# An early PSUM bank for expert 1's first chunk, x2's transpose copied on DVE, and another DVE order at the last expert

## The chip, the cores and the metric

One Trainium2 chip; the same program runs on 8 cores, each on its own 512 tokens, with no traffic between the cores. The metric is the device time in microseconds (us) of the slowest core. Engines: PE (TensorE), ACT (ScalarE), DVE (VectorE), POOL (GpSimd), SP (which only issues transfers). PE writes into PSUM, eight banks of 128 x 512 fp32, which ACT and DVE read.

## The reference

A transformer block with adaptive layer norm, attention and a dense mixture of 8 experts of which each token takes its best two. The part that the change touches, with `x` the residual after attention:

```
h = layernorm(x) * (1 + cb) + sb
logits = h @ Wr + br                                  # [tokens, 8]
weights = softmax(where(logits >= second_largest, logits, -inf))
g = gelu(h @ W1[e] + b1[e])                           # every expert e, 128 -> 512
y = sum over e of weights[:, e] * (g @ W2[e] + b2[e]) # 512 -> 128
out = x + gb * y
```

## The kernel before

**Tiles.** Everything after the attention lies transposed: 128 features by 512 tokens. The hidden width of 512 is cut into four chunks `j` of 128. `HALF` is 256 tokens. Expert 0 works in two token halves; experts 1 to 7 take all 512 tokens at once.

**Split operands.** A matmul operand is kept as a rounded fp32r part and the rest: `whi`/`wlo` for weights, `h2hi`/`h2lo` for the input, `sphi`/`splo` for the gelu output `gel`. So each product is three matmuls. `up(e)` makes chunk `j` in bank `ps_u[j]` (L384, L385, L388), ACT's `gelu` (L520) takes it to `gel`, ACT rounds two chunks at a time (`round_units`, L531), DVE subtracts (`rest_units`, L737), and `down(e)` (L416 to L418) contracts the four chunks into one output bank. A call of `up` or `down` over 512 tokens is 12 matmuls of 128x512. DVE then applies the token weight (`gate(e)`, L743) and adds to the accumulator `acc` (`add(e)`, L754). `gel`, `sphi` and `splo` have two buffers, by `e % 2`.

**Banks.** `ps_u` is banks 5, 6, 7, 0 for chunks 0 to 3; `up(e)` chunk `j` waits until ACT has read that bank for the expert before. `ps_o` is banks 1 to 4. Bank 3 holds the transpose of the residual (`ps_x2T`, L367), which ACT copies to `acc` (L558) after expert 2; `down(2)`, which writes bank 3, waits for that. Bank 2 held the second attention transpose and first gets an expert's output in `down(1)`.

**Order.** Each engine runs its list in the order written, and waits for counting semaphores. PE's order around expert 1 is: transposes of the second half of the normalised input (L285), `up_first(0, 1)` and `up_second(0, 1)` (expert 0, second token half), `logits(1)` (L373), `up(1)`, `down(0)` for both halves, `turn_gates()` (L379, transposes of the token weights, which wait for DVE's `wgt`, L801), `up(2)`, `down(1)`, and from there `up(e + 1)`, `down(e)`. ACT's order is gelus of expert 0's first half, rounding of them, gelus of the second half, `gelu(1, 0)`, the tanh of the router (L545, waits for DVE's `dlt`), and the other gelus of expert 1. DVE's order there is `split_input(1)` (L701), `rest_units(0, 0)`, the router up to `keep` (L773 to L782), `round_units(0, 1)` (L728), `rest_units(0, 1)`, the router down to `wgt`.

**The end.** `down(7)` is cut by token halves and by pairs of chunks: 12 matmuls of 128x256 for chunks 0 and 1, then 12 for chunks 2 and 3, the latter waiting for `rest_units(7, 1)`. DVE gates and finishes each half (L850, L856), and SP sends it out.

Of the kernel before, what the change touches and what calls it, by code (L numbers as in the profile page):

```python
# [20 lines left out]
def adaln_block(nc, first, x, wm_first, k, late, w, gates, out):  # L21
# [12 lines left out]
    E, _, HW = w.shape  # L34
# [22 lines left out]
    with ExitStack() as ctx:  # L57
# [91 lines left out]
        ps_x2T = ps[3]  # L149
        ps_x = ps[4]  # L150
        ps_u = ps_s
        ps_o = (ps[1], ps[2], ps[3], ps[4])
        NO = len(ps_o)
        ps_last = (ps_o[(E - 1) % NO], ps_o[E % NO])
# [48 lines left out]
        with nc.Block() as block:  # L203
# [74 lines left out]
            def _(pe):  # L278
# [108 lines left out]
                def up_rest(e, j, c):  # L387
                    pe.matmul(ps_u[j][:, c], whi[:, e, tile(j)], h2lo[:, c], start=False, stop=True).then_inc(s["u_ready"], 1)  # L388

                def up_first(e, h):  # L390

                    wait_low(pe, e, 0)
                    for j in range(HC):
                        if h == 1:
                            pe.wait_ge(s["gel_ready"], chunks_up_to(e, j, h) - HC)
                        up_rounded(e, j, half(h))

                def up_second(e, h):
                    pe.wait_ge(s["h2_split"], h + 1)
                    for j in range(HC):  # L400
                        up_rest(e, j, half(h))

                def up(e):
                    wait_low(pe, e, 0)
                    for j in range(HC):
                        pe.wait_ge(s["gel_ready"], chunks_up_to(e, j) - HC)
                        up_rounded(e, j, slice(0, GT))
                        up_rest(e, j, slice(0, GT))
# [18 lines left out]
                logits(0)  # L427
                up_second(0, 0)
                turn_input2(1)
                pe.wait_ge(s["h2_hi"], 2)  # L430
                up_first(0, 1)
                up_second(0, 1)
                logits(1)
                up(1)
                down(0, ps_o[0], half(0), part=0)
                down(0, ps_o[0], half(1), part=1).then_inc(s["o_ready"], 1)
                turn_gates()
# [18 lines left out]
            @block.scalar  # L456
            def _(act):
                act.dma_start(x_sb[:, :, :], x).then_inc(x_in, 16)

                def table(func, at):  # L460
                    act.activation(warm[:, at:at + 1], mhalf[:, 0:1], func)

                act.wait_ge(s["zeroed"], 1)
                table(ACT.Exp, 0)
                act.wait_ge(first_in, 16)
                act.activation(sil[:, 0:1], c_col, ACT.Exp, scale=-1.0).then_inc(s["cexp"], 1)


                def hi_w_part(e, part):
                    act.wait_ge(w_in[e], 16)  # L470
                    c = slice(part * H, (part + 1) * H)
                    act.activation(whi[:, e, c], wraw[:, e, c], ACT.Copy).then_inc(s["w_hi_one"], 1)

                def hi_w(e):
                    act.wait_ge(w_in[e], 16)
                    act.activation(whi[:, e, :], wraw[:, e, :], ACT.Copy).then_inc(s["w_hi_act"], 1)  # L476


                act.wait_ge(s["kraw_ps"], 1)
                act.activation(kraw[:, :], ps_k[:, :], ACT.Copy).then_inc(s["kraw_ready"], 1)  # L480
                act.wait_ge(s["mod_ready"], 1)
                for h in range(2):
                    act.wait_ge(s["ht_ps"], h + 1)
                    act.activation(ht[:, half(h)], ps_ht[h][:, 0:HALF], ACT.Identity, bias=mod[:, SA:SA + 1],
                                   scale=mod[:, CA:CA + 1]).then_inc(s["ht_ready"], 1)

                def exps(t):
                    act.wait_ge(s["nmax_ready"], t + 1)
                    act.activation(probs[:, t, :], ps_s[t][:, :], ACT.Exp, bias=nmax[:, t:t + 1],
                                   accum_out=rsum[:, t:t + 1]).then_inc(s["exp_done"], 1)  # L490

                def probs_T(t):
                    act.wait_ge(s["pt_ps"], t + 1)
                    act.activation(pt[:, t, :], ps_pt[t % 2][:, :], ACT.Copy).then_inc(s["pt_ready"], 1)  # L494

                exps(0)
                exps(1)
                probs_T(0)
                exps(2)
                probs_T(1)  # L500
                exps(3)
                hi_w_part(1, 0)
                probs_T(2)
                probs_T(3)
                table(ACT.Gelu, 1)
                hi_w_part(1, 1)

                def input2_T(h):
                    act.wait_ge(s["h2_ps"], h + 1)
                    act.wait_ge(s["mod2_ready"], 1)  # L510
                    act.activation(h2hi[:, half(h)], ps_h2[h][:, 0:HALF], ACT.Identity, bias=mod[:, SB:SB + 1],
                                   scale=mod[:, CB:CB + 1]).then_inc(s["h2_hi"], 1)

                def gelu(e, j, h=None):
                    act.wait_ge(s["u_ready"], chunks_up_to(e, j, h))
                    if e >= EARLY:
                        act.wait_ge(s["sp_ready"], split_count(e - 2, 1 if e - 2 < EARLY else j // HB))
                    n = e * HC + j
                    c = slice(0, GT) if h is None else half(h)
                    act.activation(gel[:, e % 2, j, c], ps_u[j][:, c], ACT.Gelu,  # L520
                                   bias=b1c[:, n:n + 1]).then_inc(s["gel_ready"], 1)


                def round_units(e, part):
                    if e < EARLY:
                        act.wait_ge(s["gel_ready"], chunks_up_to(e, HC - 1, part))
                    else:
                        act.wait_ge(s["gel_ready"], chunks_up_to(e, (part + 1) * HB - 1))
                    if e > 1:
                        act.wait_ge(s["o_ready"], e - 1)  # L530
                    act.activation(split_part(sphi, e, part), split_part(gel, e, part), ACT.Copy).then_inc(s["sp_hi_act"], 1)  # L531

                input2_T(0)
                hi_w(2)
                act.wait_ge(late_in, 16)
                gelu(0, 0, 0)
                input2_T(1)
                for j in range(1, HC):
                    gelu(0, j, 0)
                round_units(0, 0)  # L540
                for j in range(HC):
                    gelu(0, j, 1)
                gelu(1, 0)
                act.wait_ge(s["dlt_ready"], 1)
                act.activation(th[:, :, :], dlt[:, :, :], ACT.Tanh, scale=0.5).then_inc(s["th_ready"], 1)  # L545
                for j in range(1, HC):
                    gelu(1, j)
                round_units(1, 0)
                round_units(1, 1)
                hi_w(3)  # L550
                gelu(2, 0)
                gelu(2, 1)
                round_units(2, 0)
                gelu(2, 2)
                gelu(2, 3)
                round_units(2, 1)
                act.wait_ge(s["x2T_ps"], 2)
                act.activation(acc[:, :], ps_x2T[:, :], ACT.Copy).then_inc(s["acc_ready"], 1)  # L558
                hi_w(4)
                for e in range(3, E):  # L560
                    for j in range(HC):
                        gelu(e, j)
                        if j % HB == HB - 1:
                            round_units(e, j // HB)

            @block.vector
            def _(dve):
# [156 lines left out]


                def round_units(e, part):
                    dve.wait_ge(s["gel_ready"], chunks_up_to(e, HC - 1, part))
                    dve.tensor_copy(split_part(sphi, e, part), split_part(gel, e, part)).then_inc(s["sp_hi"], 1)  # L728

                def rest_units(e, part):  # L730
                    if (e, part) == (0, 0):
                        dve.wait_ge(s["sp_hi_act"], 1)
                    elif (e, part) == (0, 1):
                        dve.wait_ge(s["sp_hi"], 1)
                    else:
                        dve.wait_ge(s["sp_hi_act"], 2 * e + part)
                    dve.tensor_tensor(split_part(splo, e, part), split_part(gel, e, part),  # L737
                                      split_part(sphi, e, part).bitcast(F32), ALU.subtract).then_inc(s["sp_ready"], 1)
# [28 lines left out]
                low_w(2, 1)  # L767
                full_input(1)
                split_input(1)
                rest_units(0, 0)  # L770

                dve.wait_ge(s["log_ps"], 2)
# [63 lines left out]
                add(4)  # L836
                rest_units(6, 1)
                gate(5)
                add(5)
                rest_units(7, 0)  # L840
                gate(6)
                rest_units(7, 1)
                add(6)


# [56 lines left out]
```

## Time and profile before

| what | value |
|---|---|
| device time, median of 3 runs | 76.49 us (76.44 to 76.58) |
| the profiled execution | 76.59 us |
| its span on the slowest core (core 2) | 74.8 us; other cores 74.3 to 74.8 |
| PE busy | 65.4 us (87%) |
| DVE, ACT, POOL busy | 57.1, 51.9, 13.2 us |
| share of the chain that ended last | PE 72%, DMA 8%, DVE 6% |

The span runs from the first to the last instruction; about 1.8 us of the time lie outside it. Times of rows are microseconds from the start of the span on core 2. The profile's ends of matmuls are modelled: a matmul of 512 columns is shown as about 0.39 us long though the next starts 0.23 us after it, so distances between starts are what counts.

### The profile page before, as it was taken

How to read it: one execution, taken by the hardware profiler on the slowest of the kernel's cores; microseconds unless marked ns; L12 is line 12 of the kernel's file. 1: busy time of each engine (PE TensorE's matmuls, PEld its weight loads, DVE VectorE, ACT ScalarE, POOL GpSimd, SP SyncE). 2: the span in 40 equal slices, each digit the busy share in tenths (PEclk: the TensorE clock that was granted, in tenths of full speed). 3: DMA queues.
4: the chain of work that ended last, by engine and by line, in shares of the span. 5: the costliest groups of instructions: out<-in, count | busy, mean ns of one | idle time of the engine just before them, and what ended most of it. 6: DMA issues, size and time to landing. Idle time of an engine off the chain costs nothing.

```text
span 74.8 us, 1430 instructions; the slowest of 8 cores (74.3 to 74.8 us)
## 1 busy us (share of the span) xinstructions
PE 65.4 (87%) x351; PEld 54.4 (73%) x351; DVE 57.1 (76%) x124; ACT 51.9 (69%) x80; POOL 13.2 (18%) x24
## 2 busy tenths in 40 slices
PE   0996899997989489999999999999999999997800
PEld 0995772796977488998888888888888888886700
DVE  0096298987589748979866879999999998759670
ACT  1700417996982999997999999996996996991000
POOL 3035203334474996000000000000000000000000
PEclk9999999999999999999999999999999999999999
DMA  0899999999820002987027968400000000000022
GB/s 0 245 62 311 275 354 324 307 316 344 305 88 9 4 0 70 335 206 234 13 72 231 283 122 277 141 0 0 0 0 0 9 0 4 0 0 0 0 69 71
DMA packets 3911, 9.50 MB, mean 127 GB/s; under 512 B 440, under 2 KB 952, under 8 KB 3904
## 3 DMA queue, kind: packets, MB, share of 16 engines
q1 hardware_dynamic: 3328, 7.58, 33.9%
q0 software_dynamic: 432, 1.57, 7.6%
q10 hardware_dynamic: 144, 0.26, 1.2%
q8 instruction: 3, 0.05, 0.2%
q14 instruction: 4, 0.03, 0.1%
HBM read 9.14 MB, written 0.28 MB: 126 GB/s over the span
## 4 chain that ended last, share of the span: by engine, by line
PE 72%; DMA 8%; DVE 6%; issue 5%; POOL 3%; ACT 1%; SPq 1%; DVEq 0%; ACTq 0%; POOLq 0%
PE ps L384 11%; PE ps L388 10%; PE ps L385 10%; PE ps L416 9%; PE ps L417 9%; PE ps L418 9%; DMA k_sb<-k 8%; PE ps L318 5%; PE ps L285 3%; PE ps L336 3%; POOL wlo L253 2%; DVE splo L737 2%; DVE msk L850 1%; ACT gel L520 1%; POOL rstd L240 1%
## 5 line engine op out<-in xcount | busy, mean ns | idle before, releaser
L520 ACT ACTIVATE gel<-ps,late_sb 128x512 f32<-128x512 f32 (+1 forms) x36 | 21.5, 635 | 3.8 <-PE ps L388 3.6
L737 DVE TENSOR_TENSOR splo<-gel,sphi 128x1024 fp32r<-128x1024 f32 x16 | 19.5, 1222 | 4.0 <-ACT sphi L531 3.9
L531 ACT ACTIVATE sphi<-gel 128x1024 fp32r<-128x1024 f32 x15 | 15.8, 1060 | 1.9
L384 PE MATMUL ps<-h2hi,wlo 128*128 128x512 f32 (+1 forms) x36 | 13.5, 381 | 1.6 <-ACT gel L520 1.3
L416 PE MATMUL ps<-sphi,wlo 128*128 128x512 f32 (+1 forms) x40 | 14.0, 349 | 0.8 <-DVE splo L737 0.8
L417 PE MATMUL ps<-splo,whi 128*128 128x512 f32 (+1 forms) x40 | 13.9, 348 | 0.0
L418 PE MATMUL ps<-sphi,whi 128*128 128x512 f32 (+1 forms) x40 | 13.9, 346 | 0.0
L385 PE MATMUL ps<-h2hi,whi 128*128 128x512 f32 (+1 forms) x36 | 13.1, 369 | 0.0
L388 PE MATMUL ps<-h2lo,whi 128*128 128x512 f32 (+1 forms) x36 | 12.4, 371 | 0.0
L384 PEld LDWEIGHTS ps<-h2hi,wlo 128*128 128x128 f32 x36 | 6.7, 187 | 3.3 <-issue 2.0
L416 PEld LDWEIGHTS ps<-sphi,wlo 128*128 128x128 f32 x40 | 7.5, 189 | 2.1 <-issue 0.9
L417 PEld LDWEIGHTS ps<-splo,whi 128*128 128x128 f32 x40 | 7.6, 189 | 1.1
L418 PEld LDWEIGHTS ps<-sphi,whi 128*128 128x128 f32 x40 | 7.6, 189 | 1.0
L764 DVE TENSOR_TENSOR wlo<-wraw,whi 128x512 fp32r<-128x512 f32 x12 | 7.9, 683 | 0.2 <-ACT whi L476 0.2
L385 PEld LDWEIGHTS ps<-h2hi,whi 128*128 128x128 f32 x36 | 6.8, 188 | 1.2
L388 PEld LDWEIGHTS ps<-h2lo,whi 128*128 128x128 f32 x36 | 6.3, 187 | 1.3
L253 POOL TENSOR_TENSOR wlo<-wraw,whi 128x512 fp32r<-128x512 f32 x4 | 6.1, 1542 | 4.3 <-DVE whi L657 2.2
L281 PE MATMUL ps<-ident 128*128 128x128 f32 x22 | 4.8, 400 | 1.9 <-POOL ident L230 1.9
L743 DVE SCALAR_TENSOR_TENSOR msk<-ps,late_sb,gbc 128x512 f32<-128x512 f32 x7 | 5.2, 747 | 0.9 <-PE ps L418 0.9
L281 PEld LDWEIGHTS ps<-ident 128*128 128x128 f32 x22 | 4.4, 305 | 1.9 <-issue 1.9
L754 DVE SCALAR_TENSOR_TENSOR acc<-msk,mod,acc 128x512 f32<-128x512 f32 x7 | 5.2, 747 | 0.2 <-DVE msk L743 0.2
L336 PE MATMUL ps<-vg,gel 128*128 128x128 f32 x32 | 4.2, 281 | 0.4 <-ACT gel L494 0.4
(101 smaller groups left out, 74.7 us busy)
## 6 DMA issues: line engine op xcount, KB each, us to landing
wraw<-w SPq DMA_DIRECT2D x8, 512.0 KB, 11.6
gbc<-gates SPq DMA_DIRECT2D x8, 256.0 KB, 6.0
whi<-w POOLq DMA_DIRECT2D x3, 512.0 KB, 6.9
late_sb<-late SPq DMA_DIRECT2D x1, 284.0 KB, 7.1
x_sb<-x ACTq DMA_DIRECT2D x1, 256.0 KB, 2.8
k_sb<-k SPq DMA_DIRECT2D x1, 256.0 KB, 5.6
late_sb<-late SPq DMA_DIRECT2D x1, 256.0 KB, 6.6
out<-outT SPq DMA_DIRECT2D x2, 128.0 KB, 1.8
```

Of the source, the lines that this page charges most:

```text
L253: pool.tensor_tensor(wlo[:, e, c], wraw[:, e, c], whi[:, e, c].bitcast(F32), ALU.subtract).then_inc(s["w_lo_pool"], 1)
L281: pe.matmul(to[:, 0:P], ident[:, :], ident[:, :], start=True, stop=True)
L384: pe.matmul(ps_u[j][:, c], wlo[:, e, tile(j)], h2hi[:, c], start=True, stop=False)
L385: pe.matmul(ps_u[j][:, c], whi[:, e, tile(j)], h2hi[:, c], start=False, stop=False)
L388: pe.matmul(ps_u[j][:, c], whi[:, e, tile(j)], h2lo[:, c], start=False, stop=True).then_inc(s["u_ready"], 1)
L416: pe.matmul(to[:, c], lo, sphi[:, e % 2, j, c], start=(j == 0), stop=False)
L417: pe.matmul(to[:, c], hi, splo[:, e % 2, j, c], start=False, stop=False)
L418: mm = pe.matmul(to[:, c], hi, sphi[:, e % 2, j, c], start=False, stop=(j == HC - 1))
L520: act.activation(gel[:, e % 2, j, c], ps_u[j][:, c], ACT.Gelu, bias=b1c[:, n:n + 1]).then_inc(s["gel_ready"], 1)
L531: act.activation(split_part(sphi, e, part), split_part(gel, e, part), ACT.Copy).then_inc(s["sp_hi_act"], 1)
L737: dve.tensor_tensor(split_part(splo, e, part), split_part(gel, e, part), split_part(sphi, e, part).bitcast(F32), ALU.subtract).then_inc(s[ ...
L764: dve.tensor_tensor(wlo[:, e, c], wraw[:, e, c], whi[:, e, c].bitcast(F32), ALU.subtract).then_inc(s["w_lo_dve"], 1)
```

## The change

It does three things.

1. A bank of its own for expert 1's chunk 0. `ps_early` is bank 2. Its three matmuls are done per token half: `up_early(0)` ahead of expert 0's second half, `up_early(1)` behind it and ahead of `logits(1)`. `up(1)` then has only chunks 1 to 3.
2. The copy of x2's transpose to `acc` goes from ACT (after expert 2) to DVE, between `split_input(1)` and `rest_units(0, 0)`.
3. At the last expert DVE rounds the first two chunks (ACT no longer does), and `gate(6)` comes after `rest_units(7, 1)` where it came before it.

```diff
--- before.py
+++ after.py
@@ -149,6 +149,7 @@
         ps_x2T = ps[3]
         ps_x = ps[4]
         ps_u = ps_s
+        ps_early = ps[2]
         ps_o = (ps[1], ps[2], ps[3], ps[4])
         NO = len(ps_o)
         ps_last = (ps_o[(E - 1) % NO], ps_o[E % NO])
@@ -387,6 +388,14 @@
                 def up_rest(e, j, c):
                     pe.matmul(ps_u[j][:, c], whi[:, e, tile(j)], h2lo[:, c], start=False, stop=True).then_inc(s["u_ready"], 1)
 
+                def up_early(h):
+                    wait_low(pe, 1, 0)
+                    pe.wait_ge(s["h2_split"], h + 1)
+                    c = half(h)
+                    pe.matmul(ps_early[:, c], wlo[:, 1, tile(0)], h2hi[:, c], start=True, stop=False)
+                    pe.matmul(ps_early[:, c], whi[:, 1, tile(0)], h2hi[:, c], start=False, stop=False)
+                    return pe.matmul(ps_early[:, c], whi[:, 1, tile(0)], h2lo[:, c], start=False, stop=True)
+
                 def up_first(e, h):
 
                     wait_low(pe, e, 0)
@@ -400,9 +409,9 @@
                     for j in range(HC):
                         up_rest(e, j, half(h))
 
-                def up(e):
+                def up(e, chunks=range(HC)):
                     wait_low(pe, e, 0)
-                    for j in range(HC):
+                    for j in chunks:
                         pe.wait_ge(s["gel_ready"], chunks_up_to(e, j) - HC)
                         up_rounded(e, j, slice(0, GT))
                         up_rest(e, j, slice(0, GT))
@@ -427,11 +436,13 @@
                 logits(0)
                 up_second(0, 0)
                 turn_input2(1)
+                up_early(0)
                 pe.wait_ge(s["h2_hi"], 2)
                 up_first(0, 1)
                 up_second(0, 1)
+                up_early(1).then_inc(s["u_ready"], 1)
                 logits(1)
-                up(1)
+                up(1, range(1, HC))
                 down(0, ps_o[0], half(0), part=0)
                 down(0, ps_o[0], half(1), part=1).then_inc(s["o_ready"], 1)
                 turn_gates()
@@ -517,7 +528,7 @@
                         act.wait_ge(s["sp_ready"], split_count(e - 2, 1 if e - 2 < EARLY else j // HB))
                     n = e * HC + j
                     c = slice(0, GT) if h is None else half(h)
-                    act.activation(gel[:, e % 2, j, c], ps_u[j][:, c], ACT.Gelu,
+                    act.activation(gel[:, e % 2, j, c], (ps_early if (e, j) == (1, 0) else ps_u[j])[:, c], ACT.Gelu,
                                    bias=b1c[:, n:n + 1]).then_inc(s["gel_ready"], 1)
 
 
@@ -554,13 +565,11 @@
                 gelu(2, 2)
                 gelu(2, 3)
                 round_units(2, 1)
-                act.wait_ge(s["x2T_ps"], 2)
-                act.activation(acc[:, :], ps_x2T[:, :], ACT.Copy).then_inc(s["acc_ready"], 1)
                 hi_w(4)
                 for e in range(3, E):
                     for j in range(HC):
                         gelu(e, j)
-                        if j % HB == HB - 1:
+                        if j % HB == HB - 1 and (e, j // HB) != (E - 1, 0):
                             round_units(e, j // HB)
 
             @block.vector
@@ -724,7 +733,11 @@
 
 
                 def round_units(e, part):
-                    dve.wait_ge(s["gel_ready"], chunks_up_to(e, HC - 1, part))
+                    if e < EARLY:
+                        dve.wait_ge(s["gel_ready"], chunks_up_to(e, HC - 1, part))
+                    else:
+                        dve.wait_ge(s["gel_ready"], chunks_up_to(e, (part + 1) * HB - 1))
+                        dve.wait_ge(s["o_ready"], e - 1)
                     dve.tensor_copy(split_part(sphi, e, part), split_part(gel, e, part)).then_inc(s["sp_hi"], 1)
 
                 def rest_units(e, part):
@@ -732,6 +745,10 @@
                         dve.wait_ge(s["sp_hi_act"], 1)
                     elif (e, part) == (0, 1):
                         dve.wait_ge(s["sp_hi"], 1)
+                    elif (e, part) == (E - 1, 0):
+                        dve.wait_ge(s["sp_hi"], 2)
+                    elif (e, part) == (E - 1, 1):
+                        dve.wait_ge(s["sp_hi_act"], 2 * e)
                     else:
                         dve.wait_ge(s["sp_hi_act"], 2 * e + part)
                     dve.tensor_tensor(split_part(splo, e, part), split_part(gel, e, part),
@@ -767,6 +784,8 @@
                 low_w(2, 1)
                 full_input(1)
                 split_input(1)
+                dve.wait_ge(s["x2T_ps"], 2)
+                dve.tensor_copy(acc[:, :], ps_x2T[:, :]).then_inc(s["acc_ready"], 1)
                 rest_units(0, 0)
 
                 dve.wait_ge(s["log_ps"], 2)
@@ -836,10 +855,11 @@
                 add(4)
                 rest_units(6, 1)
                 gate(5)
+                round_units(7, 0)
+                rest_units(7, 0)
                 add(5)
-                rest_units(7, 0)
+                rest_units(7, 1)
                 gate(6)
-                rest_units(7, 1)
                 add(6)
```

PE, from the transposes of the second input half (bank 1) to the first matmuls of expert 0 on that half (bank 5). Before:

```order
L285 MATMUL ps1<-ident,xh 128x128 [waits xhat2,pt_ready]
L285 MATMUL ps1<-ident,xh 128x128
L384 MATMUL ps5<-h2hi,wlo 128x256 [waits h2_hi,w_lo_pool,gel_ready]
L385 MATMUL ps5<-h2hi,whi 128x256
L384 MATMUL ps6<-h2hi,wlo 128x256 [waits gel_ready]
L385 MATMUL ps6<-h2hi,whi 128x256
```

Of the change:

```order
L286 MATMUL ps1<-ident,xh 128x128 [waits xhat2,pt_ready]
L286 MATMUL ps1<-ident,xh 128x128
L395 MATMUL ps2<-h2hi,wlo 128x256 [waits w_lo_pool,h2_split]
L396 MATMUL ps2<-h2hi,whi 128x256
L397 MATMUL ps2<-h2lo,whi 128x256
L385 MATMUL ps5<-h2hi,wlo 128x256 [waits h2_hi,w_lo_pool,gel_ready]
L386 MATMUL ps5<-h2hi,whi 128x256
L385 MATMUL ps6<-h2hi,wlo 128x256 [waits gel_ready]
```

Three matmuls of 256 tokens into bank 2 now stand ahead of the ones that wait for `h2_hi`. PE, from the last matmul of `up_second(0, 1)` (bank 0) on through the logits. Before:

```order
L388 MATMUL ps0<-h2lo,whi 128x256
L373 MATMUL ps4<-late_sb,h2 128x8 [waits h2_ready]
L373 MATMUL ps4<-late_sb,h2 128x8
L384 MATMUL ps5<-h2hi,wlo 128x512 [waits w_lo_pool,gel_ready]
L385 MATMUL ps5<-h2hi,whi 128x512
L388 MATMUL ps5<-h2lo,whi 128x512
L384 MATMUL ps6<-h2hi,wlo 128x512 [waits gel_ready]
```

Of the change:

```order
L389 MATMUL ps0<-h2lo,whi 128x256
L395 MATMUL ps2<-h2hi,wlo 128x256 [waits w_lo_pool,h2_split]
L396 MATMUL ps2<-h2hi,whi 128x256
L397 MATMUL ps2<-h2lo,whi 128x256
L374 MATMUL ps4<-late_sb,h2 128x8 [waits h2_ready]
L374 MATMUL ps4<-late_sb,h2 128x8
L385 MATMUL ps6<-h2hi,wlo 128x512 [waits w_lo_pool,gel_ready]
```

Three matmuls into bank 2 now stand ahead of the logits, and the three of 512 tokens into bank 5 are gone, so that the first matmul behind the logits is chunk 1's (bank 6). DVE, from `gate(5)` (reads bank 2) to the first gating of the last output (bank 4). Before:

```order
L743 SCALAR_TENSOR_TENSOR msk<-ps2,late_sb,gbc 128x512 [waits o_ready,gbc_in5]
L754 SCALAR_TENSOR_TENSOR acc<-msk,mod,acc 128x512 [waits gated,added]
L737 TENSOR_TENSOR splo<-gel,sphi 128x1024 [waits sp_hi_act]
L743 SCALAR_TENSOR_TENSOR msk<-ps3,late_sb,gbc 128x512 [waits o_ready,gbc_in6]
L737 TENSOR_TENSOR splo<-gel,sphi 128x1024 [waits sp_hi_act]
L754 SCALAR_TENSOR_TENSOR acc<-msk,mod,acc 128x512 [waits gated,added]
L850 SCALAR_TENSOR_TENSOR msk<-ps4,late_sb,gbc 128x256 [waits gbc_in7,last_o]
```

Of the change:

```order
L760 SCALAR_TENSOR_TENSOR msk<-ps2,late_sb,gbc 128x512 [waits o_ready,gbc_in5]
L741 CAST sphi<-gel 128x1024 [waits gel_ready,o_ready]
L754 TENSOR_TENSOR splo<-gel,sphi 128x1024 [waits sp_hi]
L771 SCALAR_TENSOR_TENSOR acc<-msk,mod,acc 128x512 [waits gated,added]
L754 TENSOR_TENSOR splo<-gel,sphi 128x1024 [waits sp_hi_act]
L760 SCALAR_TENSOR_TENSOR msk<-ps3,late_sb,gbc 128x512 [waits o_ready,gbc_in6]
L771 SCALAR_TENSOR_TENSOR acc<-msk,mod,acc 128x512 [waits gated,added]
L870 SCALAR_TENSOR_TENSOR msk<-ps4,late_sb,gbc 128x256 [waits gbc_in7,last_o]
```

A rounding (CAST) is new, `add(5)` stands behind the first subtraction of expert 7, and the gating that reads bank 3 behind the second.

## Rows read from the trace of the kernel before

**Rows 1.** Waits of PE over the span: who waited for whom, us, times, longest.
```profile
PE ps L384 <- ACT gel L520: 1.3, 2, 1.1
...
PE ps L416 <- DVE splo L737: 0.8, 1, 0.8
```

**Rows 2.** Timeline of PE, 25 to 34: start us, us, engine, operation [idle before].
```profile
25.26 0.36 PE L384 MATMUL ps<-h2hi,wlo 128*128 128x256 f32 x1 [1.07 <-ACT gel L520]
...
27.65 0.47 PE L384 MATMUL ps<-h2hi,wlo 128*128 128x512 f32 x1 [0.24 <-ACT gel L520]
...
30.53 0.28 PE L416 MATMUL ps<-sphi,wlo 128*128 128x256 f32 x1
...
31.95 0.28 PE L416 MATMUL ps<-sphi,wlo 128*128 128x256 f32 x1
```

**Rows 3.** Timeline of PEld (weight loads) at 33.3.
```profile
33.29 0.40 PEld L379 LDWEIGHTS ps<-ident,wgt 128*8 128x8 f32 x4
```

**Rows 4.** Windows: busy us of each engine (instructions), TensorE clock.
```profile
33.70:67.05 33.35, 33.35 (x147) 27.11 (x145) 29.57 (x36) 29.32 (x39) 0.00 (x0) 1.00 0.26 77
```

**Rows 5.** Timeline of ACT, 27 to 29.
```profile
27.05 2.38 ACT L520 ACTIVATE gel<-ps,late_sb 128x256 f32<-128x256 f32 x5
```

**Rows 6.** Source view of the gelu line, 28.6 to 29.5: ns min/median/max, first/last start.
```profile
L520 ACT ACTIVATE gel<-ps,late_sb x2: 483/586/689, 28.1 to 28.7; 128x256 f32<-128x256 f32 x1, 128x512 f32<-128x512 f32 x1
```

**Rows 7.** Timeline of DVE, 24.2 to 34.
```profile
25.79 0.43 DVE L701 TENSOR_TENSOR h2lo<-h,h2hi 128x256 fp32r<-128x256 f32 x1 [0.17 <-DVE h L695]
27.25 1.23 DVE L737 TENSOR_TENSOR splo<-gel,sphi 128x1024 fp32r<-128x1024 f32 x1 [1.03 <-ACT sphi L531]
...
29.37 0.69 DVE L728 CAST sphi<-gel 128x1024 fp32r<-128x1024 f32 x1
30.16 1.23 DVE L737 TENSOR_TENSOR splo<-gel,sphi 128x1024 fp32r<-128x1024 f32 x1
...
32.91 0.19 DVE L801 TENSOR_TENSOR wgt<-em,einv 128x32 f32<-128x32 f32 x1
```

**Rows 8.** DVE groups with shapes apart: count, busy us, mean ns.
```profile
L806 DVE COPY gT<-ps 8x512 f32<-8x512 f32 x1 | 0.7, 672 | 0.0
```

**Rows 9.** Timeline of POOL, 23 to 27.4.
```profile
23.79 3.58 POOL L253 TENSOR_TENSOR wlo<-wraw,whi 128x512 fp32r<-128x512 f32 x2 [1.09 <-DVE xh L687]
```

**Rows 10.** Timeline of ACT at the last expert.
```profile
62.54 1.39 ACT L520 ACTIVATE gel<-ps,late_sb 128x512 f32<-128x512 f32 x2 [0.59 <-PE ps L388]
...
66.44 1.06 ACT L531 ACTIVATE sphi<-gel 128x1024 fp32r<-128x1024 f32 x1
```

**Rows 11.** Timeline of DVE at the last expert.
```profile
63.20 0.75 DVE L743 SCALAR_TENSOR_TENSOR msk<-ps,late_sb,gbc 128x512 f32<-128x512 f32 x1
64.12 0.75 DVE L754 SCALAR_TENSOR_TENSOR acc<-msk,mod,acc 128x512 f32<-128x512 f32 x1 [0.17 <-DVE msk L743]
65.24 1.22 DVE L737 TENSOR_TENSOR splo<-gel,sphi 128x1024 fp32r<-128x1024 f32 x1 [0.37 <-ACT sphi L531]
67.41 0.75 DVE L743 SCALAR_TENSOR_TENSOR msk<-ps,late_sb,gbc 128x512 f32<-128x512 f32 x1 [0.94 <-PE ps L418]
68.08 1.21 DVE L737 TENSOR_TENSOR splo<-gel,sphi 128x1024 fp32r<-128x1024 f32 x1
69.21 0.74 DVE L754 SCALAR_TENSOR_TENSOR acc<-msk,mod,acc 128x512 f32<-128x512 f32 x1
70.49 0.48 DVE L850 SCALAR_TENSOR_TENSOR msk<-ps,late_sb,gbc 128x256 f32<-128x256 f32 x1 [0.54 <-PE ps L418]
```

**Rows 12.** Timeline of PE at the last expert.
```profile
64.09 0.39 PE L388 MATMUL ps<-h2lo,whi 128*128 128x512 f32 x1
...
68.38 0.28 PE L418 MATMUL ps<-sphi,whi 128*128 128x256 f32 x1
...
70.10 0.28 PE L418 MATMUL ps<-sphi,whi 128*128 128x256 f32 x1
```

**Rows 13.** Timeline of PEld at the last expert.
```profile
69.40 0.19 PEld L416 LDWEIGHTS ps<-sphi,wlo 128*128 128x128 f32 x1 [0.95 <-issue]
```

## The prediction

> **What bounds the kernel now.** I read the waits of PE first. After the start-up, PE lacks work in few places: 1.3 us before matmuls that wait for a gelu, nearly all of it in one wait of 1.1, and 0.8 us before one matmul of the last `down`, which waits for `splo` [rows 1]. The windows view says what lies between: from 33.70 to 67.05 PE is busy for 33.35 of 33.35 us at full granted clock, while DVE and ACT have some 4 us each to spare [rows 4]. By my count of the program there are 144 matmuls of 512 columns in it (six calls of `up`, six of `down`), so 0.232 us each. So PE's order and speed set the time from the second half of the input on, and an edit is worth what it takes out of PE's two gaps. What ACT or DVE save elsewhere is worth nothing. I then read the timelines of PE, ACT and DVE around both gaps, since an engine that is not the bound still decides when a gap closes.
>
> **Expert 1's early chunk: what it removes.** PE has nothing to do for 1.07 us before 25.26, that is from 24.19, because the rounded second half of the input is not there [rows 2]. `up_early(0)` puts three matmuls of 256 columns there. Such a matmul costs 0.118 us: the 12 from 30.53 to 31.95 take 1.42 [rows 2]. Its operands are old by then (first input half, POOL's low weights of expert 1), so the cost is 0.36 us and ends near 24.7, and 25.26 stays. If that cover were gone it would cost 0.36 us on PE. `up_early(1)` adds another 0.36 us ahead of the logits; the slack for it is the wait before the first 512-column matmul at 27.65, 0.24 us as shown [rows 2], and it grows, as follows.
>
> `up(1)` before starts at 27.65 with chunk 0, which needs the first gelu of expert 0's second half, and takes 2.88 us to 30.53 [rows 2]. Now it starts with chunk 1, which needs the second of these gelus. The gelus start at 27.05 [rows 5] and the fourth at 28.1 [rows 6], so one each 0.36 us; the second starts at 27.41, lasts 0.48 [rows 6] and lets PE in at 28.0 (the same lag as before: first gelu over at 27.52, PE at 27.65). Three of twelve matmuls are gone, 3 x 0.232 = 0.70, so 2.18 us remain and `down(0)` starts at 28.0 + 2.18 = 30.2 instead of 30.53: **0.35 us earlier**. The logits end near 27.8 instead of 27.4, and DVE takes them only when `rest_units(0, 0)` is through, at 27.25 + 1.14 = 28.39 [rows 7], so that delay is covered.
>
> **Where most of these 0.35 us go.** PE's next wait is for the token weights. DVE finishes `wgt` at 32.91 + 0.19 = 33.10 [rows 7]; its chain runs without a stop from `rest_units(0, 0)`, which starts at 27.25 when ACT's first rounding lands, and nothing in the change makes that rounding earlier. PE loads the first weights of these transposes at 33.29, at its own pace [rows 3]. With everything 0.35 us earlier it would be there at 32.94, but may not start before 33.10 plus the lag from DVE to PE. At the end of the kernel that lag is 0.11: `splo` over at 68.08 + 1.21 = 69.29, weight load at 69.40 [rows 11, 13]. So 33.21, and PE is ahead by only 0.08 us; call it **0.1 us**. In between, the second half of `down(0)` moves to 31.6; it needs `rest_units(0, 1)`, over at 30.16 + 1.23 = 31.39 [rows 7], with 0.1 to spare. After 33.7 PE never waits and carries its 0.1 to the end.
>
> **The copy of x2's transpose.** On ACT it stood where PE was full for 33 us, so taking it away gives nothing. On DVE a copy of 512 columns out of PSUM by 8 partitions took 0.672 us [rows 8]; by 128 partitions I take the same, since a gating of 128x512 out of PSUM with one more operand took 0.75 [rows 11], which is the upper bound. It follows `h2lo`, which ends at 26.22, and DVE then stood idle 1.03 us until 27.25 [rows 7]. So it is over by 26.9 to 27.0 and costs nothing, with 0.25 to 0.35 to spare. If it did not fit, each excess would delay `wgt` one for one.
>
> **The last expert.** Before, the last 12 matmuls wait for the second subtraction of expert 7. DVE makes `gate(6)` first (67.41), for which it waited 0.94 us, and starts the subtraction at 68.08 [rows 11]. PE's preceding matmul started at 68.38 [rows 12], so the next could have come at 68.50; its weights could have been loaded at 68.38 but were at 69.40 [rows 13]. The sixth of the 12, which completes the first token half, starts at 70.10 [rows 12]; unheld it would be 68.50 + 5 x 0.12 = 69.10. So **1.0 us** if the subtraction comes in time. DVE's new list, by distances between starts:
>
> - The rounding needs the second gelu of expert 7, over at 62.54 + 1.39 = 63.93 [rows 10]; with 0.1 of lag 64.03 (`gate(5)`, started 63.20, is over by 63.95 [rows 11]).
> - Rounding to subtraction 0.79, as from 29.37 to 30.16 [rows 7]: 64.82. Before it was 65.24 [rows 11].
> - Subtraction to `add(5)` 1.13, as from 68.08 to 69.21: 65.95. An independent operation starts 0.08 before its forerunner ends (67.41 + 0.75 against 68.08), so 0.74 - 0.08 = 0.66 on, at 66.61, comes the second subtraction [rows 11].
> - That one needs ACT's rounding. ACT no longer makes the first one, so its fourth gelu follows the matmul of 64.09 [rows 12]: 64.09 + 0.39 and the lag of 0.11 (which is also that from PE to DVE: a matmul of 70.10 + 0.28, the gating at 70.49 [rows 11, 12]) give 64.6, 0.69 for the gelu [rows 6] and 0.11 of lag 65.4, and 1.06 for the rounding [rows 10] 66.5, instead of 67.50. In time, just.
> - The subtraction is over at 66.61 + 1.21 = 67.8. PE wants it at 68.38: 0.5 us to spare.
> - `gate(6)` at 66.61 + 1.13 = 67.74, `add(6)` 0.92 later (63.20 to 64.12 [rows 11]) at 68.66, and DVE is free for the last gating at 69.3. That one now follows PE's sixth matmul, 0.39 us behind its start as before (70.10 to 70.49 [rows 11, 12]): 69.49.
>
> The delayed gating thus stays behind PE by 0.15 us only. Everything past it (two gatings, two final operations, the sends) keeps its distances, so 70.49 becomes 69.49. All of this list hangs on PE's times, so the 0.1 from expert 1 adds.
>
> **Sum.** 1.0 + 0.1 + 0 = 1.1 us. The profiled execution, 76.59 (74.8 of span and 1.8 around it), would become 75.49; it stood 0.1 above the median of the runs, so I predict 76.49 - 1.1 = **75.4 us**.
>
> **A price weighed.** The copy now runs while POOL makes low weights (two subtractions from 23.79 on, 3.58 us together, the second to 27.37 [rows 9]). DVE's `h2lo` subtraction at 25.79, in the middle of it, took 0.43 us and had waited only for the operation in front of it [rows 7]; so I give the copy no delay. The Trainium skill, "SBUF — State Buffer", in its part on the shared port pair, says that DVE and GpSimd take a pair of ports as an exclusive lock for a whole instruction, but that a DVE instruction with at most one SBUF input and outside the two-port modes does not contend. By the lock applied to the copy the sum would be 76.2 us, as the third rival below works out; by the exception it stays 75.4. No row here shows a 128x512 copy beside POOL.
>
> **Rivals.**
>
> - *DVE sets the last gating* (0.15). Its spare time is 0.15 us over seven steps. If none of the operations overlapped its forerunner's end (0.08 each), the last gating would come some 0.3 to 0.4 later, near 69.8; the gain at the end is then 0.7 and the time 75.7. Against it: the overlaps stand in the rows of this very stretch.
> - *The token weights don't hold PE* (0.07). Should `wgt` come sooner, the whole 0.35 us counts: 76.49 - 1.35 = 75.15. Against it: no link of DVE's chain moves.
> - *The copy waits for POOL* (0.04). It would start at 27.37 and `rest_units(0, 0)` at 28.04 instead of 27.25; `wgt` is 0.8 late, PE loads those weights at 34.0 instead of 33.29, a loss of 0.7 us. The time is 76.49 - 1.0 + 0.7 = 76.2.
> - *Slower: ACT's last rounding keeps everybody* (0.02). Behind it now stand the second subtraction, `gate(6)`, `add(6)` and the last gating: 0.1 + 1.13 + 0.92 + 0.66 = 2.8 us from its end. Before it ended at 66.44 + 1.06 = 67.50 [rows 10]. The change is lost when it ends at 70.49 - 2.8 = 67.7, and at 68.0 the time is 76.49 + 0.3 - 0.1 = 76.7. For it: under the old order its lateness was hidden by `gate(6)`. Against it: it has a rounding of 1.06 us less in front.
> - *No difference* (0.02): the time saved on PE comes back as a wait of DVE's last gating for `add(6)`, with the point at 70.4: 76.4.
>
> **How the numbers follow.** My forecast has 0.70: 75.2 to 75.6, from 0.05 to 0.2 at expert 1 and 0.85 to 1.05 at the end. A measurement of this kernel can't tell less than about 0.2% (0.15 us) from no change. All cases but the last two are faster by more: 0.96; within 0.2% 0.02, slower 0.02. The range of 75.15 to 75.85 takes in the second rival's value and nearly all of the first.
>
> **What would show it.** In the changed kernel: three 256-column matmuls in PE's gap near 24.3 and the next at 25.26; `up(1)` starting at 28.0; a PE wait of 0.2 to 0.3 us for `wgt` before L379's successor, which was not there; a copy of 0.67 us inside DVE's wait before the first subtraction; no wait of PE in the last `down`, and only a short one of DVE before the last gating. Wrong would be: a PE wait for `gel` of more than 0.7 us before `up(1)`, the subtraction of expert 0 later than 27.25, or the last gating starting at once behind `add(6)`, later than 69.5.

## The result: 1.0 us less, as forecast within a tenth

Two runs gave 75.67 and 75.79 us against 76.47 (ratio 0.990, 95% interval 0.988 to 0.992), 0.7 us less. The changed kernel timed once more gave 75.39, 75.44, 75.52 and 75.59 us, where the kernel before gave a median of 76.68: ratio 0.9857 (0.983 to 0.988), that is 1.1 us less. In some runs of either kernel some of the cores are slowed, as one is in the first profile of the changed kernel; such runs are left out of every ratio here, and what follows is read from the profile of the repeated run (label `again`).

The cores reach expert 0's second half at 25.2 to 25.8 us by the span's start in that profile, 25.4 to 25.8 in the one before. That scatter is as large as the edits, so I measure from DVE's second `h2lo` subtraction to the first gating of the last output. In every kernel below this **distance** is the same on all eight cores, within 0.05 us. Before it is 70.49 - 25.79 = 44.70 [rows 7, 11]; now it is 43.66 (43.65 to 43.67). So 1.04 us are gained between these two points, on every core of both profiles of the changed kernel.

The rows below are of core 7 of the repeated run, whose subtraction starts at 25.84, 0.05 later than that of the rows before: take 0.05 off for a comparison. In the list of PE's waits on that core the one for `splo`, of 0.8 us, is gone, and PE waits 0.9 us before the gelu-bound matmuls instead of 1.3 [rows 1]. The timeline of PE around expert 1 (start us, us, operation, in brackets the idle time before it):

```profile
24.05 0.36 PE L395 MATMUL ps<-h2hi,wlo 128*128 128x256 f32 x1
...
25.30 0.36 PE L385 MATMUL ps<-h2hi,wlo 128*128 128x256 f32 x1 [0.66 <-ACT gel L531]
...
28.07 0.47 PE L385 MATMUL ps<-h2hi,wlo 128*128 128x512 f32 x1 [0.23 <-ACT gel L531]
...
30.25 0.28 PE L425 MATMUL ps<-sphi,wlo 128*128 128x256 f32 x1
...
33.31 0.60 PE L380 MATMUL ps<-ident,wgt 128*8 128x128 f32 x4
```

The first three early matmuls (from 24.05) lie in the gap and move nothing behind them: 25.30 was 25.26 [rows 2]. The second three (from 26.97) move the logits from 26.91 to 27.33, but DVE takes these at 28.45, where it took them at 28.39 before, so nothing comes of it. `up(1)` starts at 28.07 and `down(0)` at 30.25 instead of 30.53 [rows 2]: with the 0.05, 0.33 us earlier. Then PE stands still, by all that follows for the token weights, though the profile names no releaser. In the timeline of its weight loads:

```profile
33.27 0.33 PEld L380 LDWEIGHTS ps<-ident,wgt 128*8 128x8 f32 x4 [0.21 <-issue]
```

DVE in the same stretch, where the copy fills the wait of 1.03 us [rows 7] down to 0.43 and the subtraction and `wgt` stay where they were (27.30 and 32.97, before 27.25 and 32.91):

```profile
25.84 0.43 DVE L710 TENSOR_TENSOR h2lo<-h,h2hi 128x256 fp32r<-128x256 f32 x1 [0.17 <-DVE h L704]
26.18 0.68 DVE L788 COPY acc<-ps 128x512 f32<-128x512 f32 x1
27.30 1.23 DVE L754 TENSOR_TENSOR splo<-gel,sphi 128x1024 fp32r<-128x1024 f32 x1 [0.43 <-ACT sphi L542]
...
32.97 0.19 DVE L820 TENSOR_TENSOR wgt<-em,einv 128x32 f32<-128x32 f32 x1
```

The last expert on ACT, then on DVE:

```profile
62.74 2.51 ACT L531 ACTIVATE gel<-ps,late_sb 128x512 f32<-128x512 f32 x4 [0.86 <-PE ps L389]
65.40 1.06 ACT L542 ACTIVATE sphi<-gel 128x1024 fp32r<-128x1024 f32 x1
```

```profile
64.17 0.69 DVE L741 CAST sphi<-gel 128x1024 fp32r<-128x1024 f32 x1 [0.31 <-ACT gel L531]
64.97 1.23 DVE L754 TENSOR_TENSOR splo<-gel,sphi 128x1024 fp32r<-128x1024 f32 x1
66.11 0.75 DVE L771 SCALAR_TENSOR_TENSOR acc<-msk,mod,acc 128x512 f32<-128x512 f32 x1
66.78 1.22 DVE L754 TENSOR_TENSOR splo<-gel,sphi 128x1024 fp32r<-128x1024 f32 x1
67.91 0.74 DVE L760 SCALAR_TENSOR_TENSOR msk<-ps,late_sb,gbc 128x512 f32<-128x512 f32 x1
68.83 0.75 DVE L771 SCALAR_TENSOR_TENSOR acc<-msk,mod,acc 128x512 f32<-128x512 f32 x1 [0.17 <-DVE msk L760]
69.50 0.48 DVE L870 SCALAR_TENSOR_TENSOR msk<-ps,late_sb,gbc 128x256 f32<-128x256 f32 x1
```

ACT's second rounding now ends at 66.46 (before 67.50 [rows 10]), and the second subtraction starts at 66.78 instead of 68.08 [rows 11]. But the first gelu of expert 7 comes 0.15 us later than before (62.74 - 0.05, before 62.54 [rows 10]) though PE is ahead: ACT stood idle for 0.86 us in front of it and not 0.59. So DVE's rounding starts at 64.17, later than it could, and DVE's last gating starts right behind `add(6)`, without a wait. PE's first matmul that needs the second subtraction, whose weights came only at 69.40 before [rows 13], and the sixth from there, in PE's timeline, are

```profile
68.42 0.28 PE L425 MATMUL ps<-sphi,wlo 128*128 128x256 f32 x1
...
69.02 0.28 PE L427 MATMUL ps<-sphi,whi 128*128 128x256 f32 x1
```

The first starts 0.12 behind its forerunner, without a wait, and 69.02 + 0.39 = 69.41 would have let the gating in 0.09 us sooner than 69.50.

### The profile page after: what moved, and what is told of

It reads as the page before. It is cut to its first block, busy times and chain, and to the rows that moved or that the text cites. A ratio compares the mean times of both kernels' runs of the same rounds, so it can differ in the third digit from the quotient of the medians.

```text
span 76.8 us, 1439 instructions; the slowest of 8 cores (73.1 to 76.8 us)
## 1 busy us (share of the span) xinstructions
PE 68.0 (89%) x354; PEld 56.4 (73%) x354; DVE 58.2 (76%) x126; ACT 50.0 (65%) x78; POOL 13.3 (17%) x24
## 4 chain that ended last, share of the span: by engine, by line
PE 75%; DMA 8%; DVE 4%; issue 4%; POOL 3%; ACT 1%; SPq 1%; DVEq 0%; POOLq 0%; ACTq 0%
PE ps L385 11%; PE ps L389 10%; PE ps L386 9%; PE ps L426 9%; PE ps L425 9%; PE ps L427 9%; DMA k_sb<-k 8%; PE ps L319 7%; PE ps L286 4%; PE ps L337 3%; POOL wlo L254 2%; PE ps L343 1%; DVE msk L870 1%; ACT gel L531 1%; PE ps L304 1%
## 5 line engine op out<-in xcount | busy, mean ns | idle before, releaser
L542 ACT ACTIVATE sphi<-gel 128x1024 fp32r<-128x1024 f32 x14 | 14.8, 1062 | 1.7
L282 PE MATMUL ps<-ident 128*128 128x128 f32 x22 | 4.3, 367 | 1.9 <-POOL ident L231 1.9
L319 PE MATMUL ps<-kT,ht 128*128 128x512 f32 x8 | 5.5, 805 | 0.0
```

Source lines behind the costliest of these rows:

```text
L282: pe.matmul(to[:, 0:P], ident[:, :], ident[:, :], start=True, stop=True)
L319: pe.matmul(ps_s[t][:, :], ht[:, tile(t)], kT[:, :], start=True, stop=True).then_inc(s["scores_ready"], 1)
```

## The experiments

| kernel | distance, us | ratio to before (95%) |
|---|---|---|
| before | 44.70 | 1 |
| the change (first runs; `again`) | 43.66 | 0.990 (0.988 to 0.992); 0.986 (0.983 to 0.988) |
| `last_only` | 43.70 | 0.988 (0.984 to 0.992) |
| `bank_only` | 44.58 | 0.999 (0.997 to 1.001) |
| `copy_only` | 44.70 | 1.000 (0.997 to 1.002) |
| `gate_later_act_rounds` | 44.59 | no interval (76.44 and 76.54 us, before 76.57) |
| `dve_rounds_gate_early` | 44.56 | 0.998 (0.996 to 1.000) |
| `copy_behind` | 44.26 | 0.995 (0.992 to 0.997) |
| `act_filler` | 43.57 | 0.986 (0.982 to 0.989) |
| `filler_first` | 43.57 | 0.987 (0.984 to 0.989) |
| `gates_later` | 43.47 | 0.982 (0.979 to 0.985) |
| `all_four` | 43.39 | 0.982 (0.979 to 0.986) |

A ratio is known to a few tenths of a per cent at best; the distances tell hundredths of a us, and the verdicts go by them.

**The change again.** 

> The changed kernel once more, unedited. Two runs of it so far gave 75.67 and 75.79 us against 76.47, a gain of 0.74, while each of its cores gains 1.04 from the second h2lo subtraction to the last gating. Theory A: the rest is chance in the start-up (the second subtraction comes at 25.3 to 26.0 us, by core and run, in both kernels), so that more runs give 75.4 to 75.7 and the distance from that subtraction to the last gating stays at 43.66 on every core. Rival: the change costs 0.3 us ahead of it; then the times stay at 75.7 to 75.8 and the subtraction is systematically later.

Measured: 75.39 to 75.59 us, distance 43.65 to 43.67. Theory A holds. The two first runs left no profile, but their spans agree: that of the median core was 73.4 and 73.5 us, in `again` 73.35 to 73.45, and in the kernel before 74.35 to 74.65. So that core had gained its 1.0 to 1.1 us already, and what was missing lies in the slowest core; that it lies in its start-up is not shown.

**The three parts alone.** For the last expert, the edits of `round_units` (on DVE, and its last-expert exception on ACT), `rest_units` and of DVE's last lines are kept and the rest is as before. DVE's last lines against the kernel before:

```diff
...
                 gate(5)
-                add(5)
+                round_units(7, 0)
                 rest_units(7, 0)
-                gate(6)
+                add(5)
                 rest_units(7, 1)
+                gate(6)
                 add(6)
...
```

> Only the last expert is changed: DVE rounds its first two chunks, gate(6) comes behind the second subtraction. ACT keeps the copy of x2's transpose, and expert 1 has its old bank. Theory A: nearly all of the gain, 0.9 to 1.0 us, ratio 0.987 to 0.988; PE no longer waits in the last down. The first gelu of expert 7, which is 0.28 us late in the changed kernel (0.86 us of idle before it, 0.58 in the kernel before), is expected late here too if the missing rounding causes it, and on time if the code moved on ACT by the missing copy causes it. Rival, that the gain is expert 1's: under 0.3 us.

Measured: distance 43.69 to 43.72, so 1.0 us, the whole of the term forecast. PE's waits no longer name `splo`. The first gelu of expert 7 is on time; the timeline of ACT:

```profile
62.28 2.79 ACT L520 ACTIVATE gel<-ps,late_sb 128x512 f32<-128x512 f32 x4 [0.58 <-PE ps L388]
```

so the missing rounding, which stands behind it, does not make it late (this and the short rows of ACT, DVE and PE below are of core 4). For the bank alone:

```diff
                 turn_input2(1)
+                up_early(0)
...
                 up_second(0, 1)
+                up_early(1).then_inc(s["u_ready"], 1)
                 logits(1)
-                up(1)
+                up(1, range(1, HC))
```

> Only expert 1's early chunk is changed. Theory A: PE is 0.35 us ahead when down(0) starts and waits 0.2 us for the token weights, so 0.07 to 0.1 us are left, ratio 0.998 to 1.0. Rival, that the whole lead counts: 0.35 us, ratio 0.995.

Measured: `down(0)` 0.33 us earlier, the weight loads of the token weights with 0.2 us of idle before them, distance 44.56 to 44.60: 0.10 to 0.14 us left. In time it can't be told from nothing. For the copy alone, on ACT and on DVE:

```diff
                 round_units(2, 1)
-                act.wait_ge(s["x2T_ps"], 2)
-                act.activation(acc[:, :], ps_x2T[:, :], ACT.Copy).then_inc(s["acc_ready"], 1)
                 hi_w(4)
...
                 split_input(1)
+                dve.wait_ge(s["x2T_ps"], 2)
+                dve.tensor_copy(acc[:, :], ps_x2T[:, :]).then_inc(s["acc_ready"], 1)
                 rest_units(0, 0)
```

> Only the copy of x2's transpose goes from ACT to DVE. Both theories: the copy takes 0.68 us in DVE's wait of 1.03, the first subtraction of expert 0 is where it was, and the time is the same, 76.4 to 76.5. If the copy delayed the token weights, PE would be later by that much at their transposes.

Measured: distance 44.70, no change. But ACT's timeline shows

```profile
61.96 1.26 ACT L520 ACTIVATE gel<-ps,late_sb 128x512 f32<-128x512 f32 x2 [0.88 <-PE ps L388]
```

the late first gelu of expert 7, with neither of the other edits. Alone it costs nothing, since `gate(6)` holds up DVE longer. The parts add up to 1.00 + 0.12 + 0 = 1.12; together they give 1.04, since DVE then holds the last gating by 0.09.

**Is it the place in ACT's code?** The moved copy takes a wait and an activation out of ACT's list. I put a wait and a one-column activation there:

```diff
                 round_units(2, 1)
+                act.wait_ge(s["x2T_ps"], 2)
+                act.activation(warm[:, 0:1], mhalf[:, 0:1], ACT.Copy)
                 hi_w(4)
```

> The changed kernel, with a wait and a one-column activation on ACT where the copy of x2's transpose was, so that ACT's list is as long as before. In the changed kernel and with the copy alone moved, the first gelu of expert 7 comes 0.28 us late (0.86 us of idle before it); with the copy left on ACT it comes on time (0.58). Theory A: the place in ACT's code decides; here the idle is 0.58 again, DVE's list at the end is some 0.2 us earlier, PE and not DVE sets the last gating, 43.57 us behind the second h2lo subtraction instead of 43.66. Rival: something else that the moved copy brings; then 0.86 and 43.66.

Measured: the gelu has 0.58 us of idle before it and the distance is 43.57 (43.56 to 43.59), both as theory A had them. DVE's rounding now starts 38.19 us behind the second `h2lo` subtraction (at 25.37 on this core), and not 38.33:

```profile
63.56 0.69 DVE L743 CAST sphi<-gel 128x1024 fp32r<-128x1024 f32 x1 [0.15 <-ACT gel L531]
```

This one leaves open whether it is the place or that ACT has something to do at that time. So the same two, at the front of ACT's list, the activation into a third column added to `warm`:

```diff
                 table(ACT.Exp, 0)
+                act.wait_ge(s["zeroed"], 1)
+                act.activation(warm[:, 2:3], mhalf[:, 0:1], ACT.Copy)
```

> The changed kernel with the same two instructions as in act_filler (a wait and a one-column activation, into a column of its own), but at the very start of ACT's list, where ACT waits for its first transfer, and not at the place of the old copy. Theory A, that the place in ACT's code makes the first gelu of expert 7 late: idle before it 0.58, last gating at 43.57. Rival, that something to do for ACT at the old copy's time matters: 0.86 and 43.66.

Measured: the timeline of ACT has

```profile
62.31 2.79 ACT L533 ACTIVATE gel<-ps,late_sb 128x512 f32<-128x512 f32 x4 [0.58 <-PE ps L389]
```

and the distance is 43.56 to 43.60. Two instructions at the very start of ACT's list, 60 us earlier, undo it. So what ACT does at the old copy's time is out, and what decides is how many instructions stand ahead of that gelu; only a difference of two was tried. It is the place in the list and not the kind of gelu: in `again` the first gelus of experts 5 and 6 have their usual 0.58 us before them. The transfers recorded in the traces hint at a cause. One packet of queue 14, of the kind `instruction`, stands near that gelu on every core of every kernel: 0.4 to 0.7 us ahead of its start where the gelu is on time, 0.6 to 1.0 us behind its start where it is late. An edit of ACT's list alone (`act_filler`) moves the packet, so it belongs to ACT's code. That ACT waits for its code in these 0.28 us fits this, but is not shown.

**Both halves of the last expert's edit.** Rounding given back to ACT, then `gate(6)` put back:

```diff
                 gate(5)
-                round_units(7, 0)
+                add(5)
                 rest_units(7, 0)
-                add(5)
                 rest_units(7, 1)
```

> The changed kernel, but ACT rounds the first two chunks of expert 7 again; gate(6) stays behind the second subtraction. Theory A: ACT's second rounding ends 1.06 us later, the second subtraction starts at 41.9 (behind the second h2lo subtraction) instead of 40.95, and DVE's list behind it (subtraction, gate(6), add(6)) sets the last gating: 44.5 to 44.6 instead of 43.66, so that nearly the whole gain of the end is gone. Rival, that moving gate(6) alone brings the gain: 43.7 to 44.0.

```diff
                 add(5)
+                gate(6)
                 rest_units(7, 1)
-                gate(6)
```

> The changed kernel, but gate(6) stands ahead of the second subtraction again; DVE still rounds. Theory A: gate(6) waits for down(6), starts at 41.5 and keeps the subtraction until 42.15, PE waits as before and the last gating is at 44.55 instead of 43.66. Rival, that the rounding on DVE alone brings the gain: 43.7 to 44.0.

Measured: 44.57 to 44.61 and 44.56 to 44.58, where 44.70 - 0.13 of the bank's lead is 44.57. Each half alone brings nothing. In the first, DVE waits for ACT's rounding and everything behind it is late; its timeline:

```profile
67.46 1.22 DVE L746 TENSOR_TENSOR splo<-gel,sphi 128x1024 fp32r<-128x1024 f32 x1 [1.14 <-ACT sphi L542]
...
70.19 0.48 DVE L861 SCALAR_TENSOR_TENSOR msk<-ps,late_sb,gbc 128x256 f32<-128x256 f32 x1
```

PE waits 0.5 us for `splo` instead of 0.8, and DVE's later `gate(6)` and `add(6)` eat what that saves. In the second, `gate(6)` waits for PE, and the subtraction stands behind it and starts at 67.62:

```profile
66.95 0.75 DVE L760 SCALAR_TENSOR_TENSOR msk<-ps,late_sb,gbc 128x512 f32<-128x512 f32 x1 [0.46 <-PE ps L427]
```

**The token weights.** The copy behind DVE's first subtraction, and the transposes of the token weights behind one chunk of `up(2)`:

```diff
-                dve.tensor_copy(acc[:, :], ps_x2T[:, :]).then_inc(s["acc_ready"], 1)
                 rest_units(0, 0)
+                dve.tensor_copy(acc[:, :], ps_x2T[:, :]).then_inc(s["acc_ready"], 1)
```

> The changed kernel, with the copy on DVE behind the first subtraction of expert 0, out of DVE's wait and in the chain to the token weights. Theory A: the token weights and PE's transposes of them come 0.6 us later, nothing catches up, and the last gating is at 44.2 to 44.3 instead of 43.66. Rival, that PE has slack there: under 0.3 us.

```diff
-                turn_gates()
-                up(2)
+                up(2, range(0, 1))
+                turn_gates()
+                up(2, range(1, HC))
```

> The changed kernel, with the transposes of the token weights behind chunk 0 of expert 2's up instead of ahead of it. Theory A: the wait of 0.2 us for the token weights is what is left of expert 1's lead of 0.33; without it the last gating comes 0.2 us earlier, 43.45 instead of 43.66 behind the second h2lo subtraction, and the time falls to 0.983 of the kernel before. Rival: another wait follows at once, and the distance stays.

Measured: 44.24 to 44.29, so 0.6 us are lost, as `wgt` comes 0.58 later (33.53, with the `h2lo` subtraction at 25.82), which is what the cover of the copy is worth; and 43.47 to 43.49, 0.19 us gained. PE's timeline of the second has no gap between `down(0)`, whose last matmul starts at 32.96, and `up(2)`:

```profile
33.08 0.40 PE L385 MATMUL ps<-h2hi,wlo 128*128 128x512 f32 x1
...
33.79 0.60 PE L380 MATMUL ps<-ident,wgt 128*8 128x128 f32 x4
```

**All together**: the later transposes, the two instructions of `act_filler`, and DVE's list with `add(5)` ahead of the rounding, in DVE's wait of 0.31 us:

```diff
                 gate(5)
-                round_units(7, 0)
-                rest_units(7, 0)
                 add(5)
+                round_units(7, 0)
+                rest_units(7, 0)
                 rest_units(7, 1)
```

> The changed kernel with the later transposes of the token weights, with add(5) ahead of the rounding on DVE at the last expert (into DVE's wait of 0.31 us there), and with the two instructions on ACT. Theory A: PE carries the whole lead of 0.35 and sets the last gating, at 43.35 to 43.4 instead of 43.66; ratio to the kernel before 0.982. Rival: DVE still sets the end, 43.45.

Measured: 43.38 to 43.40, 1.31 us less than before and 0.27 less than the change, times of 75.02 to 75.57 us. In time it can't be told from `gates_later`, and against the changed kernel the intervals (0.979 to 0.986 and 0.983 to 0.988) overlap; the distances order them.

## Why the prediction came out, and which of its steps missed

- **What bounds the kernel**: right. What was gained came out of PE's two gaps, and the copy of 0.58 us that ACT no longer makes was worth nothing (`copy_only`). "What ACT or DVE save elsewhere is worth nothing" was not quite right: what ACT saved made a gelu late and cost 0.09.
- **Expert 1's lead** of 0.35 at `down(0)`: right, 0.33. **What is left of it**, forecast 0.08 to 0.1: 0.10 to 0.14, or 0.13 by PE's matmuls (`up(2)` starts at 33.66, before at 33.74). I had compared weight loads, 33.29 against 33.21. But before, the loads ran ahead of matmuls that were still in the way (the first matmul of the token weights started at 33.39, 0.1 behind its load), while after a wait it follows 0.04 behind (33.27, 33.31). The matmuls are what must be compared. `gates_later` shows that the wait for `wgt` took the rest.
- **The copy**: right in its duration (0.68 for 0.67), its place and its price of nothing. It started at 26.18, 0.34 us after `h2lo`, while POOL subtracted from 23.84 to 27.43, and was held by nothing, so the third rival is out. The Trainium skill, "SBUF — State Buffer", "Who interferes with whom", says that a DVE instruction with at most one SBUF input and outside the two-port modes does not contend with GpSimd. This trace agrees: the copy reads PSUM and took its 0.68 us beside POOL. `copy_behind` shows that its cover was needed. Missed: that taking two instructions from ACT makes one of its gelus 0.28 us late; the prediction had nothing for it.
- **The last expert**: 1.0 forecast, 1.0 alone. The distances between DVE's starts were right to 0.02 each (rounding to subtraction 0.80, subtraction to `add(5)` 1.14, on to the subtraction 0.67, to `gate(6)` 1.13, to `add(6)` 0.92, to the gating 0.67). Wrong was the start of the list: the rounding at 64.17 - 0.05 = 64.12 instead of 64.03 - 0.13, 0.22 late. This is the step by which the rounding needs the second gelu of expert 7, over at 63.93, and 0.1 of lag. The late gelu is 0.14 or 0.15 of it, by `act_filler`; the rest is the lag from the end of that gelu to the rounding, 0.17 us in `act_filler` and `again`, where I had taken 0.1. With the 0.04 by which the distances add up to more, that is 0.26 where the list had 0.15 to 0.17 to spare, and DVE set the last gating by 0.09: the first rival, in part, with another cause than it had. Of my own signs of being wrong, the last gating starting at once behind `add(6)` came true, though at 69.45 and not later than 69.5.
- **Sum**: 1.1 forecast, 1.04 by the traces, made of 1.00 + 0.12 less the 0.09 that DVE holds (1.03). So two misses of opposite sign, a lead taken too small and a DVE taken as free, partly cancel in it; that part is luck. The time came out at the upper side: 75.39 to 75.59 in the repeated run, but 75.67 and 75.79 in the first two, outside the 75.2 to 75.6 that I gave my own forecast and inside the whole range.
- **The slower rival**: its mechanism is real. With both roundings back on ACT (`gate_later_act_rounds`) the last gating comes 2.73 us behind the start of the second subtraction (that rival had 2.7), and the gain is nil apart from the bank's; it did not turn into a loss.

## What to carry to other kernels

Two edits that are worth nothing apart may be worth a microsecond together, when one wait hides the other: follow the list of the engine behind a wait to its end before pricing either. A lead of the bounding engine is worth only what its next wait leaves, here 3 us further on; moving the waiting instruction behind work that is ready keeps the lead. And measure small edits by the distance between two fixed operations on the same core, when the start-up scatters by more than the edit.

## What the runs showed of the hardware

The number of instructions ahead of an activation can decide its start. With two instructions less on ACT (a wait and an activation), the first gelu of expert 7 had 0.85 to 0.88 us of idle before it on every core of every such kernel, without that 0.57 to 0.59; two small instructions 60 us earlier restored it. The distances above are repeated within 0.05 us from core to core.

In the first profile of the changed kernel core 6 waited 1.2 us for `k`; its granted clock was then 0.55 from 8 to 11 us and 0.50 from 11 to 14, which is the lower level of 1.2 GHz, and it reached the second `h2lo` subtraction at 28.98 where the others did at 25.3 to 26.0. The wait alone doesn't make the clock fall: core 3 of `again` waited 1.3 us for `k`, and its granted clock stayed at 1.00 from 5 to 17 us. And a granted clock of 1.00 in the rows doesn't exclude such a delay: core 3 of `copy_only` and core 0 of `act_filler` reached that subtraction at 28.75 and 28.70, with 8 matmuls recorded from 11 to 14 us (9 on core 6, 12 on core 5 of the first profile), while their rows give 1.00. What slowed them is open.
